# Edge attention of a graph network: one tile of K|V rows in every eight supers is fetched by ScalarE row by row

### What does this kernel compute?

```python
h = relu(layernorm(x))
Q, K, V = h @ WQ + bQ, h @ WK + bK, h @ WV + bV          # per node, 64 wide
E = edge_attr @ WE + bE                                  # per edge, 64 wide
score = K[src] * Q[dst] / sqrt(8) * E
weight = exp(clip(score.sum over each head, -5, 5))
out = x + segment_sum(V[src] * weight, dst)
```

### What was edited?

ScalarE fetches the last of the eight tiles (tile 7) of the supers in slots 11 and 4. It loads 512 edge numbers into one partition, reads 16 row numbers into registers in each super, and issues 16 transfers of one 512-byte row each, in parts of 5, 5 and 6 among its other work; eight supers make up the 128 rows of a tile. GpSimd leaves these gathers out in its loop, and VectorE waits for both. ScalarE's loop has its last round unrolled separately.

```diff
@@ -71,6 +71,11 @@
 NWINDOW = -(-N // WINDOW)
 UNROLL = 16
 HOT = 4
+ROW_SLOTS = [11, 4]
+ROW_TILE = TILES - 1
+PARTS = UNROLL // len(ROW_SLOTS)
+ROWS = P // PARTS
+ROW_PARTS = [(0, 5), (5, 10), (10, ROWS)]
 NITER = NSUPER // UNROLL
 STORE_LAG = 4
 assert GP * GQ == NGROUP and NITER * UNROLL == NSUPER and OVERLAP % G == 0
@@ -157,6 +162,7 @@
         SLOT = TILES * 2 * F
         SLOT_AT = {12: 0, 13: SLOT, 14: RW, 15: RW + SLOT, 4: 2 * RW, 5: 2 * RW + SLOT, 6: 3 * RW, 7: 3 * RW + SLOT,
                    8: 4 * RW, 9: 4 * RW + SLOT, 10: 5 * RW, 11: 5 * RW + SLOT}
+        row_idx = [sb(f"row_idx{n}", [1, GROUP], I32) for n in range(len(ROW_SLOTS))]
         idx_slot = [sb(f"idx_slot{k}", [P, TILES], U32) for k in range(UNROLL)]
         kv = [sb(f"kv{k}", [P, TILES, 2 * F]) for k in range(4)]
         kv += [acc[:, SLOT_AT[k]:SLOT_AT[k] + SLOT].rearrange("p (t f) -> p t f", t=TILES) for k in range(4, UNROLL)]
@@ -210,6 +216,8 @@
 
         attr_loaded, q_loaded = sems("attr_loaded", 2), sems("q_loaded", 2)
         gather_begun, kv_gathered = sem("gather_begun"), sems("kv_gathered", UNROLL)
+        row_idx_loaded, rows_fetched = sems("row_idx_loaded", len(ROW_SLOTS)), sems("rows_fetched", len(ROW_SLOTS))
+        fetch_begun = sem("fetch_begun")
         idx_staged, onehot_built, ke_done, keq_done = (sem(n) for n in ("idx_staged", "onehot_built", "ke_done", "keq_done"))
         logits_done, clip_done, weight_done, msg_done, added = (sem(n) for n in ("logits_done", "clip_done", "weight_done", "msg_done", "added"))
         attrT_done, attrT_copied, onehotT_done, onehotT_copied = (sem(n) for n in ("attrT_done", "attrT_copied", "onehotT_done", "onehotT_copied"))
@@ -255,6 +263,9 @@
 
         def centred(c):
             return x_sb[:, c * CF:(c + 1) * CF] if c < NCHUNK else x_edge[c - NCHUNK][:]
+
+        def looped_tiles(k):
+            return [t for t in range(TILES) if k not in ROW_SLOTS or t != ROW_TILE]
 
         block = ctx.enter_context(nc.Block())
 
@@ -397,13 +408,13 @@
                                                 bass.IndirectOffsetOnAxis(early_idx[:, early * HALVES + half, g:g + 1], 0)).then_inc(x_gathered[early], 16)
 
 
-            def gather(sup, k, slot_used):
+            def gather(sup, k, slot_used, cols=range(TILES)):
                 pool.wait_ge(idx_staged, sup + 1 - EARLY)
                 if slot_used:
                     pool.wait_ge(msg_done, sup + 1 - UNROLL)
 
                 pool.sem_inc(gather_begun, 1)
-                for t in range(TILES):
+                for t in cols:
                     pool.indirect_dma_start(kv[k][:, t, :], None, kv_table,
                                             bass.IndirectOffsetOnAxis(idx_slot[k][:, t:t + 1], 0)).then_inc(kv_gathered[k], 16)
 
@@ -418,7 +429,7 @@
             with pool.If(any_outside(pool) < 1):
                 with pool.Fori(1, NITER) as i:
                     for k in range(UNROLL):
-                        gather(UNROLL * i + k, k, True)
+                        gather(UNROLL * i + k, k, True, looped_tiles(k))
             with pool.Else():
                 pool.wait_ge(q_stored[0], 32 * (NCHUNK // 2))
                 pool.wait_ge(q_stored[1], 32 * (NCHUNK // 2))
@@ -527,17 +538,72 @@
                     rows = slice(half * WINDOW, (half + 1) * WINDOW)
                     nc.scalar.copy(carry[rows, :], win_ps[rows, :]).then_inc(carried, 1)
 
+            def load_row_idx(sup, n):
+                act.dma_start(row_idx[n][:], src[bass.ds(sup * SUPER + GROUP, GROUP)].rearrange("(o e) -> o e", o=1)).then_inc(row_idx_loaded[n], 16)
+
+            def row_numbers(i, k, first, final):
+                n, part = k // PARTS, k % PARTS
+                if n == 0 and not first:
+                    sup, loads = UNROLL * i + ROW_SLOTS[0], i
+                elif n == 1 and not final:
+                    sup, loads = UNROLL * (i + 1) + ROW_SLOTS[1], i + 1
+                else:
+                    return []
+                if part == 0:
+                    act.wait_ge(row_idx_loaded[n], 16 * loads)
+                    act.sem_inc(fetch_begun, 1)
+                    act.wait_ge(msg_done, sup - UNROLL + 1)
+                    act.sem_inc(fetch_begun, 1)
+                numbers = row_idx[n][:, part * ROWS * G:(part + 1) * ROWS * G].rearrange("o (p g) -> o p g", g=G)[:, :, G - 1]
+                return nc.values_load_multi_w_load_instructions(
+                    numbers, engines=(mybir.EngineType.Activation,), min_val=0, max_val=N - 1,
+                    skip_runtime_bounds_check_because="src holds row numbers of x")[1]
+
+            def fetch_rows(k, nodes, part_of):
+                n, row = k // PARTS, k % PARTS * ROWS
+                for r in range(*part_of) if nodes else []:
+                    act.dma_start(kv[ROW_SLOTS[n]][row + r:row + r + 1, ROW_TILE, :], kv_table[bass.ds(nodes[r], 1), :]
+                                  ).then_inc(rows_fetched[n], 16)
+
+            def load_next_row_idx(i, k):
+                if k == 0:
+                    load_row_idx(UNROLL * (i + 1) + ROW_SLOTS[1], 1)
+                if k == PARTS:
+                    load_row_idx(UNROLL * (i + 1) + ROW_SLOTS[0], 0)
+
             with act.If(any_outside(act) < 1):
+                for s in range(2):
+                    act.wait_ge(kv_stored[s], 32 * (NCHUNK // 2))
                 for k in range(UNROLL):
                     turned(k, k, k >= 2)
+                    load_next_row_idx(0, k)
+                    nodes = row_numbers(0, k, True, False)
+                    fetch_rows(k, nodes, ROW_PARTS[0])
                     if k > 0:
                         weights(k - 1, k == 1)
+                    fetch_rows(k, nodes, ROW_PARTS[1])
+                    if k > 0:
                         carry_on(k - 1)
-                with act.Fori(1, NITER) as i:
+                    fetch_rows(k, nodes, ROW_PARTS[2])
+                with act.Fori(1, NITER - 1) as i:
                     for k in range(UNROLL):
                         turned(UNROLL * i + k, k, True)
+                        load_next_row_idx(i, k)
+                        nodes = row_numbers(i, k, False, False)
+                        fetch_rows(k, nodes, ROW_PARTS[0])
                         weights(UNROLL * i + k - 1, False)
+                        fetch_rows(k, nodes, ROW_PARTS[1])
                         carry_on(UNROLL * i + k - 1)
+                        fetch_rows(k, nodes, ROW_PARTS[2])
+                for k in range(UNROLL):
+                    sup = NSUPER - UNROLL + k
+                    turned(sup, k, True)
+                    nodes = row_numbers(NITER - 1, k, False, True)
+                    fetch_rows(k, nodes, ROW_PARTS[0])
+                    weights(sup - 1, False)
+                    fetch_rows(k, nodes, ROW_PARTS[1])
+                    carry_on(sup - 1)
+                    fetch_rows(k, nodes, ROW_PARTS[2])
                 weights(NSUPER - 1, False)
                 carry_on(NSUPER - 1)
             with act.Else():
@@ -740,11 +806,14 @@
                     dst_rel[:, bass.ds(HALVES * sup, HALVES), :].rearrange("p h g -> p g h")[:, :, :, None].to_broadcast([P, G, HALVES, WINDOW]),
                     ALU.is_equal).then_inc(onehot_built, 1)
 
-            def messages(sup, rounds, k):
+            def messages(sup, rounds, k, fetches=None):
 
 
                 if rounds is None:
                     dve.wait_ge(rows_copied, FIRST_PAIR[NCHUNK + k + 1])
+                elif fetches is not None and k in ROW_SLOTS:
+                    dve.wait_ge(kv_gathered[k], 16 * (TILES - 1) * fetches + (16 * TILES if k >= EARLY else 0))
+                    dve.wait_ge(rows_fetched[ROW_SLOTS.index(k)], 16 * P * fetches)
                 else:
                     dve.wait_ge(kv_gathered[k], 16 * TILES * rounds)
                 stage_idx(sup + UNROLL, k)
@@ -804,7 +873,7 @@
                         build_shift(sup - 1, False)
                         before = (k - 1) % UNROLL
                         rounds = i if k == 0 or before < EARLY else i + 1
-                        messages(sup - 1, rounds, before)
+                        messages(sup - 1, rounds, before, fetches=i)
                 add_x(NSUPER - 2, NSUPER % 2, NSUPER // 2, True)
                 build_shift(NSUPER - 1, False)
                 messages(NSUPER - 1, NITER, UNROLL - 1)
```

### What did one profiled run look like?

One profiled execution on the slowest core, in us unless ns is written; L12 is line 12 of the kernel. 1 busy time (PEld: TensorE's weight loads), 2 busy tenths in 40 slices (PEclk: granted clock), 3 DMA queues, 4 the chain that ended last, 5 costly groups with the idle time before them and its releaser, 6 DMA issues.

```text
span 2106.1 us, 37800 instructions
## 1 busy us (share of the span) xinstructions
PE 1599.5 (76%) x10024; PEld 1289.2 (61%) x10024; DVE 1006.6 (48%) x2244; ACT 438.4 (21%) x1194; POOL 1573.3 (75%) x1675
## 2 busy tenths in 40 slices
PE   6997777877777777777777777778777777777775
PEld 3666666666666666566666566566666565666664
DVE  5454544444444444454455455445444444544443
ACT  3442111112112111112112121111111121111111
POOL 7767777777777777777777777777777777777775
PEclk9999877677777778777787777777777777777776
DMA  7523333333333333333333333333333333333332
GB/s 176 136 74 86 95 94 89 94 89 94 94 88 93 94 89 94 92 89 93 93 90 94 93 93 89 93 94 93 88 93 88 94 93 91 90 93 94 87 87 64
DMA packets 240690, 197.28 MB, mean 94 GB/s; under 512 B 146758, under 2 KB 212506, under 8 KB 240462
## 3 DMA queue, kind: packets, MB, share of 16 engines
q0 software_dynamic: 53248, 106.54, 19.9%
q1 hardware_dynamic: 186675, 89.62, 16.2%
q10 hardware_dynamic: 664, 0.13, 0.1%
HBM read 179.67 MB, written 16.42 MB: 93 GB/s over the span
## 4 chain that ended last, share of the span: by engine, by line
SPq 45%; DMA 18%; issue 17%; POOL 8%; PE 8%; DVE 3%; ACTq 0%; ACT 0%; POOLq 0%; DVEq 0%
DMA out<-out_win 18%; SPq L315 16%; SPq L308 9%; SPq L312 9%; POOL acc L407 7%; SPq L324 6%; SPq L298 4%; PE bank_pair L884 4%; DVE out_win L789 2%; PE bank_pair L881 2%; POOL kv L407 1%; PE wide L868 1%; SPq L323 0%; PE bank_pair L938 0%; DMA attr<-in_edge_attr 0%
## 5 line engine op out<-in xcount | busy, mean ns | idle before, releaser
L407 POOL DMA_INDIRECT acc<-kv_table,idx_slot x1200 | 1132.7, 944 | 375.8 <-issue 361.2
L407 POOL DMA_INDIRECT kv<-kv_table,idx_slot x384 | 362.3, 943 | 117.7 <-issue 114.9
L789 DVE TENSOR_TENSOR out_win<-wide,x_win 128x64 f32<-128x64 f32 x208 | 46.7, 225 | 838.7 <-DMA out<-out_win 788.2
L930 PE MATMUL wide<-ident,attr 128*128 128x128 f32 x832 | 188.6, 367 | 235.5 <-DMA attr<-in_edge_attr 233.2
L938 PE MATMUL bank_pair<-w_edge,attrT 128*128 128x128 f32 x1664 | 361.7, 385 | 0.0
L938 PEld LDWEIGHTS bank_pair<-w_edge,attrT 128*128 128x128 f32 x1664 | 310.2, 279 | 73.8 <-issue 73.8
L988 PE MATMUL wide<-msg,onehot 128*64 128x64 f32 x1664 | 157.6, 245 | 224.4 <-DVE msg L769 223.7
L973 PE MATMUL bank_pair<-q_win,onehotT 128*128 128x128 f32 x1664 | 299.0, 340 | 0.2 <-issue 0.2
L988 PEld LDWEIGHTS wide<-msg,onehot 128*64 128x64 f32 x1664 | 127.8, 153 | 265.4 <-issue 234.7
L973 PEld LDWEIGHTS bank_pair<-q_win,onehotT 128*128 128x128 f32 x1664 | 286.8, 259 | 0.4 <-issue 0.4
L930 PEld LDWEIGHTS wide<-ident,attr 128*128 128x128 f32 x832 | 120.0, 181 | 264.6 <-DMA attr<-in_edge_attr 213.1
(11 more groups left out here) (100 smaller groups left out, 1350.8 us busy)
## 6 DMA issues: line engine op xcount, KB each, us to landing
attr<-in_edge_attr SPq DMA_DIRECT2D x208, 256.0 KB
acc<-kv_table,idx_slot POOLq DMA_INDIRECT x1200
q_win<-q_table SPq DMA_DIRECT2D x416, 16.0 KB
x_win<-in_x SPq DMA_DIRECT2D x416, 16.0 KB
out<-out_win SPq DMA_DIRECT2D x416, 16.0 KB
kv<-kv_table,idx_slot POOLq DMA_INDIRECT x384
kv_table<-kvq_out SPq DMA_DIRECT2D x10, 560.0 KB
q_table<-kvq_out SPq DMA_DIRECT2D x10, 280.0 KB
```

What stands on the lines that cost most here:

```text
L407: pool.indirect_dma_start(kv[k][:, t, :], None, kv_table, bass.IndirectOffsetOnAxis(idx_slot[k][:, t:t + 1], 0)).then_inc(kv_gathered[k], 16)
L930: last = nc.tensor.transpose(attrT_ps[:, g, :], attr[s].rearrange("p h g f -> p (h g f)")[:, 2 * g * F:2 * (g + 1) * F], ident[:])
```

### What were the times without the change?

| | before |
|---|---|
| median of 3 runs | 2107.15 us (2106.9 to 2107.59) |
| profiled execution, own time | 2107.94 us |
| its span | 2106.1 us |
| TensorE busy | 1599.5 us (76%) |
| GpSimd busy | 1573.3 us (75%) |
| VectorE busy | 1006.6 us (48%) |
| ScalarE busy | 438.4 us (21%) |
| share of the DMA engines, queue of GpSimd / of SyncE | 19.9% / 16.2% |
| mean traffic | 94 GB/s |
| granted TensorE clock, mean | 0.78 |

### What happened to the run time?

New time over old: 1.2883, so slower.

| | before | after |
|---|---|---|
| median | 2107.37 us (2106.9 to 2108.0, 4 runs) | 2712.29 us (2710.25 to 2725.71, 4 runs) |
| ratio, 95% interval | | 1.2883 (1.2847 to 1.2919) |
| profiled execution, time / span | 2107.94 / 2106.1 us | 2710.25 / 2708.3 us |
| windows written from 500 to 1900 us | 151, so 9.27 us per super | 111, so 12.61 us per super |
| TensorE / GpSimd / VectorE / ScalarE busy | 76 / 75 / 48 / 21% | 69 / 57 / 37 / 16% |

The account below looks back on a forecast made before the run. The prediction took ScalarE's queue to bound the loop: 7.0 + 0.5 + 2.1 us make 9.6 to 9.7 us against 9.27 us, so 0.4 us over 200 supers adds 80 us to 2095 us, about 2175 us (range 2092 to 2290 us).

Parts of the forecast that it names:

- ScalarE's pace outruns the loop's, so it is slower: Main loop: ScalarE would need 9.6 to 9.7 us per super against the loop's 9.27 us; chance of slower 0.55.
- 0.5 us to read the row numbers into registers: ScalarE's queue, each super: reading the row numbers into registers was put at 0.5 us.
- 16 x 0.44 = 7.0 us of transfers: ScalarE's queue, each super: 16 row transfers estimated at 0.44 us each from SyncE's and small fixed-address ones, 7.0 us.
- the forecast's own sum: ScalarE per super: 7.0 us transfers, 0.5 us register reads and 2.1 us existing operations make 9.6 to 9.7 us.
- The loop takes ScalarE's pace: ScalarE's copies, exponential and carries stand in every super's chain, so its excess of 0.4 us over 200 supers costs 80 us.
- 12 us at best: Kernel's end: of 30 us saved on GpSimd, 12 us kept, as 21 windows after 1900 us at 9.27 us end near 2095 us.
- the forecast's 1.255 us: GpSimd's time per gather: 0.94 us plus 0.30 us ahead of it; 24 gathers fewer take 30 us off GpSimd.
- The way to the other side: Main loop: rows cost 0.30 us, ScalarE near 8 us, SyncE still paces, 2095 us; chance of faster by over 0.2% 0.35.

### Why was the prediction wrong?

**The main cause.** ScalarE's queue work stands on a ring that every super goes round, each step waiting for the one before: the copies of the turned tiles, the exponential, the messages, the window sums, the carries, the next copies. In each super the change put a register load of 16 numbers (3.56 us, about 2.6 us of it not covered by the copies) and five row transfers (1.94 us) before the exponential, and six (2.07 us) before the next copies. The period went from 9.27 to 12.6 us, and the kernel from 2107.4 to 2712.3 us, a ratio of 1.2883 (1.2847 to 1.2919). With the gathers skipped and nothing on ScalarE the kernel took 2079.4 us; with the load and one of the 16 transfers 2199.9 us; with the 16 transfers from one number read 2095.8 us; with both 2712.3 us. Neither half alone does it: each nearly fits beside a pace that SyncE sets anyway, and what doesn't fit is paid in full.

**"ScalarE's pace outruns the loop's, so it is slower": right.** The direction and the engine were right, the time (2175 us forecast, 2290 us at most) was far too low. The steps that failed:

- **0.5 us to read the row numbers into registers: the mis-sized term.** It measured 3.56 us. The forecast had no row beside the 0.5 us. SyncE's loads of one number in the kernel before took 0.27 us, and I took one instruction to be one such cost, whatever number of registers it fills:

```profile
L315 SPq TENSOR_LOAD <-base_i x828: 260/268/293, 145.0 to 2095.6; - x166
```

The kernel changed to read one number shows 0.45 us, so each further register costs (3.56 - 0.45) / 15 = 0.21 us. The Trainium skill, on the page "Runtime: NRT & Kernel Launch" (section "Instruction fetch mechanics"), gives about 200 ns per register for such a load, in bulk too; by that figure 16 registers are an estimated 3.2 us. The trace agrees, with 0.21 us per further register and the numbers in on-chip memory. The page "DMA: Bandwidth & Descriptors" of the Trainium skill (section "Latency and other measured facts") gives a floor of about 600 ns for a `tensor_load`; the 0.45 us here, and 0.27 us on SyncE, are below it, and the measurement decides.
- **16 x 0.44 = 7.0 us of transfers: somewhat too high.** They came at 0.37 us each with their register steps, 5.7 us by the timeline (1.94 + 1.69 + 2.07). This hid a part of the first error: the sum of the parts should have been about 2.1 + 3.6 + 5.7 = 11.4 us, and 200 supers at 11.4 instead of 9.27 us are 426 us, still not 605. (With 3.56 us put into the forecast's own sum it would read 7.0 + 3.6 + 2.1 = 12.7 us, close to the 12.6 us measured; that is a coincidence of a transfer priced too high and a ring that wasn't looked at.)
- **"The loop takes ScalarE's pace", the sum of its queue against 9.27 us: the step of method that failed.** The sum tells how long the queue is occupied; the period is that only when every piece lies in a gap of the ring. The pieces lay before the exponential, which VectorE had ready 4.6 us earlier (its operand `clipped` done at 1303.63, exponential at 1308.22), and the waits for TensorE behind it, 2.50 and 1.24 us, had only five transfers in them. Moving the load behind the exponential and the transfers to 7, 3 and 6 gave 2383.7 us and 10.85 us per super with the same work, 329 us back. That is below 11.4 us, as the sequencer issues some transfers while the engine still copies.
- **The clock wasn't in the sum.** TensorE waits more, its mean granted clock fell from 0.77 to 0.61 between the levels of 1.2 and 2.4 GHz, and its window sums are on the ring. In one super of each the waits of the two carries were 1.92 and 0.67 us before and 2.50 and 1.24 us after; on average they grew by 0.6 us together (2.10 and 0.76 us before, 2.27 and 1.17 us after). Eight more transposes per super in TensorE's wait raised the clock to 0.74 and took 73 us off.

**"12 us at best" from 24 gathers fewer: wrong as well.** With the gathers only left out the kernel took 2079.4 us, 30 us less than before (0.9864, 0.9848 to 0.9881). That GpSimd issues without a pause and binds only at the end was right, and its last gather came 30.0 us earlier (one every 1.25 us by their starts; the forecast's 1.255 us is a hair too much). But the other engines kept up with it: the windows at the end came 8.64 us apart and not at the 9.27 us of the middle, and the last super waited 0.34 us for its gather. The 20 windows that came faster are those that SyncE stores from the unrolled code behind its loop; that this code is why is argued from that, no run tests it. The rate of the steady loop was carried into a stretch where other code runs.

**The way to the other side**, in which a row costs 0.30 us, ScalarE stays near 8 us (16 x 0.30 + 0.5 + 2.1 are 7.4) and SyncE's round trip still paces the loop at 2095 us, was drawn rightly as a mechanism: with 16 transfers in place and one number read, SyncE's round trip paced the loop again, at 9.3 us per super, and the time was 2095.8 us. That the number fits as well is luck. A transfer took 0.37 us and not 0.30, it needed a read of 0.45 us where 16 numbers take 3.56, and the 2095 us rested on a gain of 12 us that would have been 30 us without the fetches.

### What carries over to other kernels?

Price register reads by the number of registers, not by the instruction, and write them down as a term of their own before giving an engine dynamic addresses to issue. Then don't compare the engine's sum with its idle time: walk the ring through the engine, and ask for each gap what ends it and whether the new piece is longer; two pieces that fit singly can cost 600 us together. And take the rate of a last, unrolled round from that round.

### What did the runs show of the hardware?

- A register load of 16 numbers from on-chip memory held ScalarE's sequencer for 3.56 us, of one number for 0.45 us. It starts while the engine still copies: at 1302.18 us, with the two copies running until 1303.16 us.
- A transfer of one 512-byte row at a register address held it for 0.214 us, about 0.37 us with the register steps, less than the 0.44 us expected from larger ones. With 16 of them in every super and one number read, the wait for SyncE's stores was 641.0 us in 150 windows, as in the kernel before (637.7 us in 151).
- ScalarE's sequencer issues transfers while the engine is still busy with a copy: in the rearranged kernel a transfer was issued at 1312.12 us, and the copy that began at 1311.89 us ran until 1312.48 us.
- TensorE's mean granted clock from 500 to 1900 us was 0.77, 0.70 and 0.61 at periods of 9.3, 9.9 and 12.6 us; eight added transposes per super raised it from 0.61 to 0.74. The period alone doesn't set it: with ScalarE's work placed otherwise it was 0.72 at 10.85 us.
